# Expert choice in one block: counting compares in the search, normalisation on ScalarE, experts in a pipeline

### What does this kernel compute?

```python
xf = x.reshape(-1, d)                                  # 4096 x 128
scores = softmax(xf @ gate_w.T, axis=-1)               # 4096 x 8
vals, idx = top_k(scores.T, k)                         # k = 512 for each expert
kept_w, flat_idx = vals.T, idx.T.reshape(-1)
y = xf[flat_idx].reshape(k, n, d)
y = (y - mu) * rsqrt(var + LN_EPS) * ln_w + ln_b       # mu, var of each token
h = gelu(einsum('knd,nfd->knf', y, fc1s) + b1s)        # 512 hidden features
out = (einsum('knf,ndf->knd', h, fc2s) + b2s) * kept_w[..., None]
xf = xf.at[flat_idx].add(out.reshape(k * n, d))
```

### What does the change do?

The two blocks become one, and the order of the work is written anew. In a search round VectorE runs three compares that also count, each against a candidate in a column, in place of one wide compare and one wide sum; between rounds it does the rest of the token statistics, and ScalarE normalises in two halves, each stored when it is done. The loads that spread the scores are issued from two queues. Ranks need fewer instructions, since the products that count also carry the marks of the chosen. All weights are turned ahead of the first lookup, in place, copied by ScalarE. Then the experts run in one loop on each engine: VectorE builds the one-hot of expert e in four pieces against a row of numbers held in PSUM, scales the output of expert e - 3, and reads the picks of e; TensorE looks up e, does the up product of e - 2 and the down product of e - 3; GpSimd gathers e and scatters e - 2.

```diff
 # search (VectorE)
-                ch.next(tt(reach, flat.unsqueeze(1).to_broadcast([128, TRIALS, EXPERTS * TILES]),
-                           cand.unsqueeze(2).to_broadcast([128, TRIALS, EXPERTS * TILES]), ALU.is_ge))
-                    nc.vector.tensor_reduce(count_bf[:, 0:TRIALS], reach, axis=AX.X, op=ALU.add).then_inc(counts, 1)
+                    for k in range(TRIALS):
+                        last = ts(reach[:, k, :], flat, cand[:, k:k + 1], None, ALU.is_ge, ALU.add, accum_out=count_bf[:, k:k + 1])
+                last.then_inc(counts, 1)
+                beside(n)
...
 # normalisation (VectorE before, ScalarE after, in two halves)
-                ts(c.o[:, t, :], c.n[:, t, :], c.mv[:, t, 0:1], c.rstd[:, t:t + 1], ALU.subtract, ALU.mult).then_inc(yn_done, 1)
+                    nc.scalar.activation(c.o[:, t, :], c.n[:, t, :], ACT.Identity, bias=shift[:, t:t + 1],
+                                         scale=c.rstd[:, t:t + 1]).then_inc(yn_done, 1)
...
+            def beside(n):
+                if n < 2:
+                    spreads(8 * n, 8)
+                elif n < 8:
+                    stats(EARLY + 2 * (n - 2), 2)
+                elif n < 10:
+                    spreads(GROUP + 8 * (n - 8), 8)
...
+            def slots(e):
+                s, at = e % 2, slice(TILES * e, TILES * e + TILES)
                 if e >= 2:
+                    dve.wait_ge(hot_used, e - 1)
+                ch.next(tt(here[:, s], slot_tile[:, at].unsqueeze(2).to_broadcast([128, TILES, PER_EXPERT]),
+                           slots_of[:, e, :].unsqueeze(1).to_broadcast([128, TILES, PER_EXPERT]), ALU.is_equal))
+                tt(vals[:, s], plane[:, e, :, 0:VALS].unsqueeze(3).to_broadcast([128, TILES, VALS, PER_EXPERT]),
+                   here[:, s].unsqueeze(2).to_broadcast([128, TILES, VALS, PER_EXPERT]), ALU.mult)
+                n = TILES // PIECES
+                for h in range(PIECES):
+                    tt(one_hot[:, s, n * h:n * h + n, :], lane[:, TILES * e + n * h:TILES * e + n * h + n].unsqueeze(2).to_broadcast([128, n, 128]),
+                       iota_bank.unsqueeze(1).to_broadcast([128, n, 128]), ALU.is_equal).then_inc(hot, 1)
+            def picks(e):
...
+                dve.wait_ge(hot_used, e + 1)
+                ch.next(nc.vector.tensor_copy(found[:, s].rearrange("p v b -> p (v b)"), hot_bank[:, 128 + 20 * e:148 + 20 * e]))
+                stt(idx[:, at], found[:, s, 1, :], 128.0, found[:, s, 0, :], op0=ALU.mult, op1=ALU.add).then_inc(picked, 1)
...
             def output(e):
                 dve.wait_ge(o_made, e + 1)
...
+            for e in range(EXPERTS + LAG):                  # VectorE, LAG = 3
+                if e < EXPERTS:
+                    slots(e)
+                if e >= LAG:
+                    output(e - LAG)
+                if e < EXPERTS:
+                    picks(e)
...
+            turn_weights(6, 2 * EXPERTS - 6)                # TensorE
+            pe.wait_ge(w_copied, 2 * EXPERTS)
+            for e in range(EXPERTS + LAG):
+                if e < EXPERTS:
+                    pe.wait_ge(planes, 3)
+                    find(e)
+                if 2 <= e < EXPERTS + 2:
+                    tokens(e - 2)
+                    up(e - 2)
+                if e >= LAG:
+                    down(e - LAG)
...
+            pool.wait_ge(normed_out, 32)                    # GpSimd
+            for e in range(EXPERTS):
+                gather(e)
+                if e == 2:
+                    pool.wait_ge(xf_out, 16)
+                if e >= 2:
+                    scatter(e - 2)
+            scatter(EXPERTS - 2)
+            scatter(EXPERTS - 1)
```

More of the change, by code:

```diff
@@ L1917, in expert_choice @@
     sem = lambda name: c.sem(f"ec_{name}")
+    WIDE = EXPERTS * TILES
+    half_words = lambda n: c.take(n // 2).bitcast(BF16)
+    wide = lambda: c.take(WIDE)
     idx = c.take(PICKS).bitcast(I32)
@@ L1922, in expert_choice @@
     fc1 = c.take(EXPERTS * FFN).rearrange("p (e k c) -> p e k c", e=EXPERTS, k=CHUNKS)
-    fc2 = c.take(EXPERTS * FFN).rearrange("p (e f) -> p e f", e=EXPERTS)
+    fc2 = c.take(EXPERTS * FFN).rearrange("p (e k c) -> p e k c", e=EXPERTS, k=CHUNKS)
+    flat_of = lambda v, e: v[:, e, :, :].rearrange("p k c -> p (k c)")
     normed = nc.dram_tensor("ec_normed", (TOK, D), F32).ap()
     result = nc.dram_tensor("ec_result", (TOK, D), F32).ap()
[L1926 to L1935, removed]
+    score, place, work, flat, ones_wide, w_left = (wide() for _ in range(6))
+    above, equal, chosen = (half_words(WIDE) for _ in range(3))
+    best, limit, need = c.take(TILES), c.take(EXPERTS), c.take(EXPERTS)
+    reach = half_words(TRIALS * WIDE).rearrange("p (k t) -> p k t", k=TRIALS)
     trial = c.take(TRIALS + 1)
@@ L1938, in expert_choice @@
     cand = c.take(TRIALS)
-    count_bf = c.take(2).bitcast(BF16)
-    member, member_bf, first = c.take(EXPERTS), c.take(64).bitcast(BF16), c.take(EXPERTS)
+    count_bf = half_words(4)
+    member, member_bf, first = c.take(EXPERTS), half_words(128), c.take(EXPERTS)
     chosen_limit = c.take(EXPERTS)
[L1942 to L1945, removed]
@@ L1960, in expert_choice @@
-    y_stats, y_mv, y_rstd, y_step, yn_done = (sem(s) for s in ("y_stats", "y_mv", "y_rstd", "y_step", "yn_done"))
+    before, big, rank_equal, rank_above, rank_chosen = (half_words(128) for _ in range(5))
+    whole, lane, slot_tile = (wide().bitcast(I32) for _ in range(3))
+    iota128, slots_of = c.take(128), c.take(PICKS).rearrange("p (e b) -> p e b", e=EXPERTS)
+    p_id, t_id = c.take(1), c.take(TILES)
+    shift = c.take(TILES)
+    VALS, PIECES = 5, 4
+    plane = half_words(WIDE * 6).rearrange("p (e t v) -> p e t v", e=EXPERTS, v=6)
@@ new lines, in expert_choice @@
+    here = c.take(2 * TILES * PER_EXPERT).rearrange("p (s t b) -> p s t b", s=2, t=TILES)
+    vals = half_words(2 * TILES * VALS * PER_EXPERT).rearrange("p (s t v b) -> p s t v b", s=2, t=TILES, v=VALS)
+    one_hot = half_words(2 * TILES * 128).rearrange("p (s t a) -> p s t a", s=2, t=TILES)
+    found = c.take(2 * VALS * PER_EXPERT).rearrange("p (s v b) -> p s v b", s=2, v=VALS)
+    rows = c.take(TOK).rearrange("p (s c) -> p s c", c=D)
+    yT = c.take(2 * KEPT).rearrange("p (r s) -> p r s", r=2)
@@ new lines, in expert_choice @@
+    ids, planes, ranks, tallied, mask_done = (sem(s) for s in ("ids", "planes", "ranks", "tallied", "mask_done"))
+    iota_out, hot, hot_used, picked = (sem(s) for s in ("iota_out", "hot", "hot_used", "picked"))
+    y_stats, y_mv, y_step, y_rstd, y_shift, yn_done = (sem(s) for s in ("y_stats", "y_mv", "y_step", "y_rstd", "y_shift", "yn_done"))
+    xf_out, normed_out = sem("xf_out"), sem("normed_out")
+    got = [sem(f"got{e}") for e in range(EXPERTS)]
+    w_turned, w_copied, y_turned, yT_done = (sem(s) for s in ("w_turned", "w_copied", "y_turned", "yT_done"))
@@ L1972, in _ @@
             sp.wait_ge(probs_ready, 1)
-            for e in range(EXPERTS):
+            for e in range(0, EXPERTS, 2):
                 sp.dma_start(flat[SHARE * e:SHARE * e + SHARE, :], score[:, TILES * e:TILES * e + TILES]).then_inc(spread, 16)
@@ L2017, in _ @@
[L2017 to L2060, removed]
@@ L2172, in expert_choice @@
-    h_made, h_done, o_made, o_done, added = (sem(s) for s in ("h_made", "h_done", "o_made", "o_done", "added"))
-    with nc.Block() as block:
-        @block.gpsimd
-        def _(pool):
-            for s in range(PICKS):
-                pool.indirect_dma_start(rows[:, s, :], None, normed, bass.IndirectOffsetOnAxis(ap=idx[:, s:s + 1], axis=0),
-                                        bounds_check=TOK - 1, oob_is_err=False).then_inc(got[s // PER_EXPERT], 16)
-            for e in range(EXPERTS):
+            pool.wait_ge(ids, 5)
@@ new lines, in _ @@
+            factors(0)
+            ch.next(nc.gpsimd.tensor_tensor(before, n_count.upto, n_count.all, ALU.subtract))
+            ch.next(nc.gpsimd.tensor_scalar(big, c.ident_bf, -8192.0, None, ALU.mult))
+            nc.gpsimd.tensor_tensor(rank_equal, before, big, ALU.add).then_inc(ranks, 1)
+            nc.gpsimd.tensor_tensor(rank_above, big, big, ALU.add).then_inc(ranks, 1)
+            pool.wait_ge(ranks, 2)
+            ch.next(nc.gpsimd.tensor_scalar(big, c.ident_bf, 4096.0, None, ALU.mult))
@@ new lines, in _, with gather @@
+            nc.gpsimd.tensor_tensor(rank_chosen, before, big, ALU.add).then_inc(ranks, 1)
+            factors(1)
+            def gather(e):
+                pool.wait_ge(picked, e + 1)
+                for n in range(PER_EXPERT * e, PER_EXPERT * e + PER_EXPERT):
+                    pool.indirect_dma_start(rows[:, n, :], None, normed, bass.IndirectOffsetOnAxis(ap=idx[:, n:n + 1], axis=0),
+                                            bounds_check=TOK - 1, oob_is_err=False).then_inc(got[e], 16)
@@ L2190, in _, with turn_weights, find, tokens @@
         def _(pe):
-            def prepare(e):
+            def turn_weights(first_group, groups):
```

(104 more changed lines are left out.)

213 lines of the change are left out of this document (69 added, 144 removed).

### Where does the old version spend its time?

The page is one execution under the profiler, slowest core; times in us unless marked ns, Lnnn a source line. Parts: engine busy times, 40 slices in busy tenths (PEclk is TensorE's granted clock), DMA queues, the critical chain, the costliest instruction groups (busy, mean ns, idle before and its releaser), DMA issues. The chain is left out here.

```text
span 2190.9 us, 25810 instructions
## 1 busy us (share of the span) xinstructions
PE 1588.8 (73%) x8422; PEld 824.9 (38%) x8422; DVE 1256.8 (57%) x2743; ACT 1080.2 (49%) x2160; POOL 819.4 (37%) x1482
## 2 busy tenths in 40 slices
PE   2799999963498851615530179159999999879998
PEld 1133333312365640513430157013333333357776
DVE  3688888856434230154468721368777778435443
ACT  1377777755333330246650022217777776645554
POOL 3455554325334235270061776533344431012111
PEclk8699999985655555857755579559999999979999
DMA  3211212100000021100003113211111111010000
GB/s 97 73 66 61 70 67 67 45 1 1 1 1 1 1 81 51 30 7 1 0 3 116 39 39 28 49 72 55 57 57 58 60 52 52 12 40 10 6 10 15
DMA packets 85097, 85.19 MB, mean 39 GB/s; under 512 B 36070, under 2 KB 67664, under 8 KB 84836
## 3 DMA queue, kind: packets, MB, share of 16 engines
q1 hardware_dynamic: 75044, 76.43, 10.5%
q0 software_dynamic: 7680, 6.06, 1.7%
q10 hardware_dynamic: 2240, 1.05, 0.2%
HBM read 59.78 MB, written 25.17 MB: 39 GB/s over the span
## 5 line engine op out<-in xcount | busy, mean ns | idle before, releaser
L921 DVE TENSOR_REDUCE arena<-psum 128x2 f32<-128x1024 f32 x512 | 602.1, 1218 | 131.1 <-PE psum L720 126.4
L836 ACT ACTIVATE arena<-psum 128x512 f32<-128x512 f32 x1024 | 554.1, 595 | 141.0 <-PE psum L733 131.9
L733 PE MATMUL psum<-arena 99*128 99x512 bf16 x1024 | 312.6, 387 | 16.4 <-DMA arena<-arena 11.8
L720 PE MATMUL psum<-arena 72*128 72x512 bf16 x1024 | 287.5, 397 | 43.0 <-POOL arena L622 20.8
L743 PE MATMUL psum<-arena 128*32 128x512 f32 x2048 | 274.3, 608 | 3.0 <-ACT arena L836 1.9
L733 PEld LDWEIGHTS psum<-arena 99*128 99x128 bf16 x1024 | 74.8, 98 | 294.0 <-ACT arena L836 224.7
L720 PEld LDWEIGHTS psum<-arena 72*128 72x128 bf16 x1024 | 96.7, 102 | 185.6 <-DVE arena L921 28.5
L2406 ACT ACTIVATE arena<-arena 128x128 f32<-128x128 f32 x252 | 102.5, 482 | 110.5 <-POOL arena L2394 110.5
L2389 POOL TENSOR_SCALAR arena<-arena 128x4 f32<-128x4 f32 x80 | 22.3, 278 | 307.5 <-DVE arena L2383 302.7
L631 POOL TENSOR_TENSOR arena<-arena 128x16 bf16<-128x16 f32 x64 | 13.8, 216 | 317.6 <-DVE arena L921 223.3
L344 ACT ACTIVATE arena<-arena 128x128 f32<-128x128 f32 x192 | 76.7, 482 | 96.2 <-POOL arena L260 70.9
(11 more groups left out here) (436 smaller groups left out, 2647.6 us busy)
## 6 DMA issues: line engine op xcount, KB each, us to landing
arena<-L_q_parts SPq DMA_DIRECT2D x192, 96.0 KB
arena<-L_k_parts SPq DMA_DIRECT2D x192, 96.0 KB
L_q_parts<-arena SPq DMA_DIRECT2D x16, 384.0 KB, 3.3
L_k_parts<-arena SPq DMA_DIRECT2D x16, 384.0 KB, 3.2
arena<-in_L_ffn_w SPq DMA_DIRECT2D x1, 2048.0 KB, 10.7
ec_result<-arena SPq DMA_DIRECT2D x1, 2048.0 KB
arena<-in_L_ffn_fc2s SPq DMA_DIRECT2D x1, 2048.0 KB, 16.4
ec_normed<-arena SPq DMA_DIRECT2D x1, 2048.0 KB
```

The source lines that it names most:

```text
L720: last = nc.tensor.matmul(bank[:, 512 * h:512 * h + 512], columns(q9[0:QK_ROWS], i, m // 2, 128 * (2 * (m % 2) + h), 128), columns(k9[0:QK ...
L733: nc.tensor.matmul(acts.bank(name), columns(k9[0:ROWS], i, g, 128 * k, 128), columns(q9[0:ROWS], i, g, 0, 512), start=True, stop=True).the ...
L836: nc.scalar.activation(prob[:, k % 2, g, :], acts.bank(name), ACT.Exp, scale=scale).then_inc(act_taken, 1)
L921: nc.vector.tensor_reduce(neg_max[:, i % 2, 2 * m:2 * m + 2], maxes.bank(("max", i, m)).rearrange("p (h t) -> p h t", h=2), axis=AX.X, op= ...
```

### How fast was the old version?

| what | us |
|---|---|
| time, median of 3 runs (lowest to highest) | 2202.04 (2201.79 to 2204.19) |
| span of the profiled execution | 2190.9 |
| expert-choice layer within it, up to the next layer's first load | 1139.2 to 1395.7 |
| softmax and statistics | 1139.2 to 1153.4 |
| search, 15 rounds | 1153.4 to 1196.2 |
| normalisation | 1196.2 to 1204.4 |
| ranks | 1204.4 to 1219.6 |
| one-hots and lookups | 1219.6 to 1267.9 |
| gathers, products beside them | 1267.9 to 1312.0 |
| scatters, products beside them, and the wait for the end | 1312.0 to 1395.7 |
| mean granted TensorE clock over the span | 0.805 |

### Did it help?

The edit saved 1.8% of the run time.

| | before | after |
|---|---|---|
| time, median of 4 runs each, same comparison (lowest to highest), us | 2201.91 (2201.46 to 2204.19) | 2163.91 (2162.47 to 2166.50) |
| ratio, with its 95% interval | | 0.9821 (0.981 to 0.9833) |
| span of the profiled execution, us | 2190.9 | 2160.8 |

The kernel is 38.0 us faster. The spans differ by 30.1 us only, because the profiled execution of before was shorter than any of its later ones, which had spans of 2199.3 to 2208.6 us. A second trace of before, with a span of 2203.4 us, stands in the middle column here; the layer is taken from its first load to the next layer's first load.

A forecast was written before the change was run, and what follows sets the result against it. The prediction took a ring of VectorE and TensorE, no longer GpSimd, to bound the expert loop. One-hots starting 26 us earlier, less 14 for an experts' stretch of 190 us against 176, gave 12 us faster: 2190 us, range 2168 to 2210.

The forecast's parts named there:

- Search: Search before the experts: three counting compares replace wide compare and sum, 12 us off 15 rounds, less 2 for statistics.
- Normalisation off VectorE: Ahead of the first one-hot: the normalisation leaves VectorE, taking 8 us off the path.
- Head and ranks: Around the search: fewer statistics ahead of it, a split spread and a shorter rank chain give about 6 us more.
- Ten groups of weight transposes: Ahead of the first lookup: transposes at the half clock stand before it and hold it some 5 us.
- the lead of the loop: Experts' stretch, from the first one-hot until the turns for experts 3 to 7: about 26 us.
- The ring: Expert loop, experts 3 to 7: VectorE and TensorE wait for each other in a circle, 22.5 us a turn, 112 us.
- The way to the other side: Expert loop: clock at half throughout, products double, 29 us a turn, about 2225 us; slower by over 0.2% given 0.20.
- From there before takes 176 us: Experts' stretch of the kernel before, from the start of the one-hots: 176 us, against 190 us forecast after the change.
- the front: The way to the first one-hot: the one-hots start about 26 us earlier.
- the end: Experts' stretch, what follows the turns for experts 3 to 7: 52 us.

### Why was the prediction wrong?

The forecast was 12 us faster with a range of 2168 to 2210; the kernel became 38.0 us faster, 2163.91 us. The direction was right, and so was what limits the expert loop. Four terms of the sum missed, all towards too little gain. Three of them lie in the experts' stretch, which was forecast 14 us longer than before and came out 10.9 us shorter than in an execution of before of about the usual length.

**The main cause.** The sure gain is made ahead of the experts. The way from VectorE's first instruction in the layer to the first one-hot fell from 80.4 to 50.9 us, by 29.5 us. Putting the wide compare and the wide sum of the search back alone made the layer 10.2 us longer; putting the normalisation back on VectorE alone 6.8 us. The other 11.7 us, of head and ranks, are read from the traces and were not put back. The pipelined experts themselves bring little: from the first one-hot to the next layer's first load the changed kernel takes 178.2 us, against 176.1 us in one trace of the kernel before (nothing) and 189.1 in another (10.9 us). With the three expert loops of the changed kernel undone (all lists first, then the products) the layer was 14.5 us shorter still.

**Search, 12 us off less 2 for the statistics placed between rounds: right.** It went from 42.8 to 33.2 us, 9.6. Compares priced at 0.3 to 0.4 us start 0.40 us apart.

**Normalisation off VectorE, 8 us: right, slightly high.** It cost 6.8 us when put back, since part of it had covered waits of the rank products.

**Head and ranks, "about 6 more": mis-sized.** They went from 29.4 to 17.7 us, 11.7: the head 6.3 (12 of the 32 statistics and all of their 32 closing steps moved from ahead of the search into it, and ScalarE's exponential was ready 2 us sooner; the spread's loads, now issued from two queues, landed 0.2 us after VectorE was ready for them), the ranks 5.4. The terms of the forecast for this way add up to 24, and it said 26; 29.5 were measured.

**Ten groups of weight transposes that "hold" the first lookup "some 5 us": failed.** They cost nothing. The last 40 transposes took 4.9 us, at a granted clock of 1.00 and not at the half clock, and the weights were copied at 1191, while the last piece of the one-hot was looked up at 1193. From the first one-hot to the third expert's picks, the lead of the loop, it took 19.4 us and not 26.

**The ring: right in kind, a bit short.** The forecast was that one engine waits for the next in a circle: VectorE builds a one-hot, TensorE looks it up and does an up and a down product, and only when VectorE has scaled that output does it start the next one-hot. VectorE does wait for the down product in every turn, five waits of 67.5 us in all, and GpSimd no longer limits (46 us busy in five turns of 104). Moving VectorE's output one expert later, with nothing else changed, took 24.3 us off the layer. A turn was put at 22.5 us and took 20.9: 104.4 us for five, not 112. The clock does fall in the pauses: in one turn the granted clock was 0.52 over tokens and up product (6.03 us for a product that takes 3.70 at 1.00) and 1.00 over the down product. With TensorE kept busy by idle transposes, the clock was 1.00 in two turns, and a turn was 18.7 us. The way to the other side, products at the low clock throughout, did not come: in all five turns the clock was back by the down product, whose groups of eight took 1.05 to 1.16 us each, as at 1.00.

**"From there before takes 176 us": the term that failed most.** It was read from one execution. The next trace of the kernel before had 189.1 us for the same stretch, with ScalarE and TensorE held up while 32 gathers were issued in a row; the timed runs, at 2201.5 to 2204.2 us, are nearer to that execution (2205.1 us) than to the one with a span of 2190.9. Against it the changed loop, which issues four gathers at a time, is 10.9 us shorter. That the standstill goes with the row is likely, not proved: with the row cut to 20 gathers in the kernel before, ScalarE's slow stretch ended some 12 us sooner, close to the end of the row, but the time fell by 5.5 us only.

The four terms: 3.5 us in the front, 6.6 in the lead, 7.6 in the turns, 13.0 in the length of before, less 2.3 at the end (54.3 us, 52 forecast), make 28.4; with the forecast 12 and with 2.2 outside the layer that is the 42.6 us between the changed kernel's trace and the longer one of before. The 2.2 us are within what the rest of the span scatters between traces (1931.7 to 1935.9 us in the changed kernel and its variants). The timed medians differ by 38.0: take off the 29.5 us of the front, and 8.5 are left for all else.

### What carries over to other kernels?

In a loop spread over engines that each run their instructions in order, with every engine working on another expert (a software pipeline), ask of every engine's loop body whether a step that waits for another engine's work of this same turn stands ahead of the step that this other engine needs next; if so, the turn costs the sum of both engines, and one more turn of lag for the waiting step may be worth more than the pipeline itself: here 24.3 us of a layer of 229.1. When a change does several things, price the stretch ahead of the pipeline with the same care: here it held 29.5 of the 38.0 us. And before a forecast rests on one profiled execution, compare its span with the timed runs: here 2190.9 us against 2202, where every other run's span was 1.7 to 1.9 us below its time, was a sign that one stretch of the profile wasn't the usual one.

### What did the runs show of the hardware?

- Long rows of indirect gathers went with a slow issue on other engines: in one trace of the kernel before, with 32 in a row, gelus came 3.5 to 4.2 us apart instead of 0.86 and products about 2 us apart on TensorE, while GpSimd's own issue kept its 1.30 us pace. The other trace of the same kernel, with the same row, did not show it. Nor did any trace of the changed kernel or its variants, which issue at most four gathers in a row without a pause.
- In the kernel before, GpSimd's 128x128 product beside VectorE's one-hot (4.54 us, both inputs in SBUF) took 4.46 us; with VectorE idle the same line took 0.40 us. In the changed kernel the one-hot reads its row of numbers from PSUM, and GpSimd's gathers beside it take 1.00 us as before; only the first gather of each of the first three experts, issued beside VectorE's product for the next expert's values (both inputs in SBUF), takes 1.56 to 1.63 us. The Trainium skill, GPSIMD Engine Reference, section Specifications, says that GpSimd's SBUF interface is shared with VectorE and contends with VectorE instructions that have two SBUF inputs; these rows agree.
- On VectorE a counting compare of 256 columns with its read of the sum cost 0.40 us from start to start, so three of them (1.2 us) undercut one 768-wide compare and one 768-wide sum (0.96 and 0.95 us).
